# One product for the queries and keys of an attention group, with the keys copied up by DMA

### What is the reference?

```python
x = x + selective_scan_mixer(layer_norm(x))          # layer 0: mixer
h = layer_norm(layer_norm(x))                         # layer 0: attention, MLP, 4 gated experts
q, k, v = split(h @ in_w.T + in_b)                    # 12 heads of 16
ctx = softmax(q @ k.T / sqrt(16)) @ v
t = h0 + ctx @ out_w.T + out_b ; t = t + mlp(t) + experts(t)
...
q, k, v = split(layer_norm(x) @ w_qkv.T)              # layer 1: attention without bias
x = x + softmax(q @ k.T / sqrt(16)) @ v @ w_proj.T + b_proj
x = x + one_of_16_experts(layer_norm(x))              # layer 1
```

### What was edited?

The weights of queries and keys are interleaved: 16 rows of queries, then 16 rows of keys, for each of the 4 heads. One product (2 matmuls of the program in place of 4) and one ScalarE move then give both. Scores need the keys on the rows of the queries, so 4 DMAs for each group copy the 16 rows of keys of each head into a new tile `kT`. GpSimd fills the tile's other rows once (row 16 is one, the rest zero); the keys that now lie on the queries' rows 16 to 31 so meet a one and zeros, which adds the same number to all scores of a query. The first group of each attention has its keys projected by a second product, as there is no time for a copy. `pair` runs four groups ahead in place of three. The loads of the MLP's and of two experts' weights move behind or between the copies of keys on SyncE, and the transposes for images 2 and 3 one turn earlier (`SECOND`).

```diff
-SECOND = 2
+SECOND = 1
-        w_qk = sb("w_qk", [P, 2, 2 * HT, P])
+        w_qk = sb("w_qk", [P, 2, HT + 1, P])
+        kT = sb("kT", [P, QK, SEQ])
-        qkT = sb("qkT", [P, QK, 2, SEQ], F32, sbk)
+        qkT = sb("qkT", [P, QK, SEQ], F32, sbk)
# SyncE
+            def move_keys(c):
+                sp.wait_ge(s_qk, c + 1)
+                if c == 1:
+                    sp.wait_ge(s_kinit, 1)
+                for h in range(4):
+                    sp.dma_start(kT[32 * h:32 * h + HD, c % QK, :], qkT[32 * h + HD:32 * h + 2 * HD, c % QK, :]).then_inc(s_kmove[c % QK], 16)
...
+            move_keys(1)
+            move_keys(2)
             sp.wait_ge(s_x1, 4)
-            for dst, name in ((w1, "w1"), (w2, "w2"), (mb2, "mb2"), ...
+            for dst, name in ((mb2, "mb2"), ...
+            for c in range(3, GROUPS):
+                move_keys(c)
+                if c == 4:
+                    sp.dma_start(w1[:], d["w1"]).then_inc(s_mw, 16)
+                if c == 5:
+                    sp.dma_start(w2[:], d["w2"]).then_inc(s_mw, 16)
+                if 6 <= c < 10:
+                    experts_weights((c - 6) // 2, [c % 2])
...
+            for c in range(GROUPS + 1, 2 * GROUPS):
+                move_keys(c)
# GpSimd, ahead of the scan's products
+            pool.wait_ge(s_wB, 5 * 16)
+            pool.tensor_copy(kT[:], qkb[:, 0:1, HT:HT + 1].broadcast_to([P, QK, SEQ])).then_inc(s_kinit, 1)
# ScalarE, pair
-                    for i in range(2):
-                        act.activation(qkT[:, c % QK, i, :], ps[:, bank, i * SEQ:(i + 1) * SEQ], ACT.Identity, ...
+                    act.activation(qkT[:, c % QK, :], ps[:, bank, 0:SEQ], ACT.Identity, ...
+                    if c == first:
+                        act.activation(kT[:, c % QK, :], ps[:, bank, SEQ:2 * SEQ], ACT.Identity, ...
# TensorE
                 def pair(c, bank=5):
-                    if c >= first + HT:
-                        pe.wait_ge(s_p, 2 * (c - HT) + 1)
+                    if c >= first + QK:
+                        pe.wait_ge(s_p, 2 * (c - QK) + 1)
                     b, p = c // HT - st * NB, c % HT
-                    for i in range(2):
+                    for i, w in enumerate((p, HT) if c == first else (p,)):
                         for k in range(2):
-                            ins = pe.matmul(ps[:, bank, i * SEQ:(i + 1) * SEQ], w_qk[:, k, 2 * p + i, :],
+                            ins = pe.matmul(ps[:, bank, i * SEQ:(i + 1) * SEQ], w_qk[:, k, w, :],
                 def scores(c):
-                    pe.wait_ge(s_qk, 2 * c + 2)
+                    pe.wait_ge(s_qk, c + 1)
+                    if c == first:
+                        pe.wait_ge(s_kfirst, st + 1)
+                    else:
+                        pe.wait_ge(s_kmove[c % QK], keys_moved(c))
...
-                            ins = pe.matmul(ps[:, h, q * SEQ:(q + 1) * SEQ], qkT[r:r + 32, c % QK, 0, q * P:(q + 1) * P],
-                                            qkT[r:r + 32, c % QK, 1, :], start=True, stop=True)
+                            ins = pe.matmul(ps[:, h, q * SEQ:(q + 1) * SEQ], qkT[r:r + 32, c % QK, q * P:(q + 1) * P],
+                                            kT[r:r + 32, c % QK, :], start=True, stop=True)
# TensorE, the head and the loop
+                pe.wait_ge(s_qk, first + 3)
+                pair(first + 3, 4)
                 scores(first + 1)
                 for c in range(first, end):
                     turned_scores(c)
...
-                    if c + HT < end:
-                        pair(c + HT)
+                    if c + QK < end:
+                        pair(c + QK)
```

More of the change, by code:

```diff
@@ L83, in program @@
         wo0 = sb("wo0", [DI, C])
-        w_qk = sb("w_qk", [P, 2, 2 * HT, P])
+        w_qk = sb("w_qk", [P, 2, HT + 1, P])
         w_v = sb("w_v", [P, 2, C])
-        qkb = sb("qkb", [P, 2, 2 * HT])
+        qkb = sb("qkb", [P, 2, HT + 1])
+        kT = sb("kT", [P, QK, SEQ])
         vb = sb("vb", [P, C])
@@ L122, in program @@
         s_v, s_vaug = sem("s_v"), sem("s_vaug")
-        s_qkp, s_qk = sem("s_qkp"), sem("s_qk")
+        s_qkp, s_qk, s_kfirst, s_kinit = sem("s_qkp"), sem("s_qk"), sem("s_kfirst"), sem("s_kinit")
+        s_kmove = [sem(f"s_kmove{b}") for b in range(QK)]
         s_s, s_mx, s_fold, s_q2, s_t, s_p, s_pv = (sem("s_s"), sem("s_mx"), sem("s_fold"), sem("s_q2"), sem("s_t"), sem("s_p"),
@@ L272, in norm_turn, with keys_moved @@
             return (n if n < 3 else n - 1) * NQT + q
+        def keys_moved(c):
+            return 64 * len([m for m in range(c % QK, c + 1, QK) if m % GROUPS])
         def projected_in(it):
@@ L354, in _, with experts_weights @@
                                      parts[q * QC:(q + 1) * QC, part, :]).then_inc(done[q], 16)
+            def move_keys(c):
[4 more added lines that the diff above has]
+                    sp.dma_start(kT[32 * h:32 * h + HD, c % QK, :], qkT[32 * h + HD:32 * h + 2 * HD, c % QK, :]).then_inc(s_kmove[c % QK], 16)
+            def experts_weights(e, halves=range(2)):
+                for half in halves:
+                    dst, name = ((ew1, "ew1"), (ew2, "ew2"))[half]
+                    sp.dma_start(dst[:, e % 2], d[name][e]).then_inc(s_w2[e % 2], 16)
@@ L356, in _ @@
+            move_keys(1)
+            move_keys(2)
             sp.wait_ge(s_x1, 4)
-            for dst, name in ((w1, "w1"), (w2, "w2"), (mb2, "mb2"), (w_g, "w_g"), (eb2, "eb2"), (iota, "iota"), (w_rt, "w_rt"),
-                              (token_row, "token_row"), (hb, "hb"), (g_b, "g_b"), (rt_b, "rt_b")):
+            for dst, name in ((mb2, "mb2"), (w_g, "w_g"), (eb2, "eb2"), (iota, "iota"), (w_rt, "w_rt"), (token_row, "token_row"),
+                              (hb, "hb"), (g_b, "g_b"), (rt_b, "rt_b")):
@@ new lines, in _ @@
+            sp.wait_ge(s_ao, NB)
+            for dst, name in ((w_qk, "w_qk1"), (w_v, "w_v1"), (w_o, "w_o1")):
+                sp.dma_start(dst[:], d[name]).then_inc(s_wC, 16)
+            for dst, name in ((fw1, "fw1"), (fw2, "fw2"), (earlier, "earlier"), (first_of, "first_of")):
+                sp.dma_start(dst[:], d[name]).then_inc(s_w3, 16)
+            sp.dma_start(sorted_rows, d["blank_rows"]).then_inc(s_blank, 16)
+            for e in range(2, NE0):
+                sp.wait_ge(s_o, NT * e)
+                experts_weights(e)
@@ L636, in pair @@
                         act.wait_ge(s_wB, 5 * 16)
-                    for i in range(2):
-                        act.activation(qkT[:, c % QK, i, :], ps[:, bank, i * SEQ:(i + 1) * SEQ], ACT.Identity,
-                                       bias=qkb[:, st, 2 * (c % HT) + i:2 * (c % HT) + i + 1]).then_inc(s_qk, 1)
+                    act.activation(qkT[:, c % QK, :], ps[:, bank, 0:SEQ], ACT.Identity,
+                                   bias=qkb[:, st, c % HT:c % HT + 1]).then_inc(s_qk, 1)
+                    if c == first:
+                        if st == 0:
+                            act.wait_ge(s_kinit, 1)
+                        act.activation(kT[:, c % QK, :], ps[:, bank, SEQ:2 * SEQ], ACT.Identity,
+                                       bias=qkb[:, st, HT:HT + 1]).then_inc(s_kfirst, 1)
                 def values(q):
@@ L904, in less_maximum @@
                     dve.wait_ge(s_fold, c + 1)
-                    dve.tensor_tensor(qkT[:, c % QK, 0, :], qkT[:, c % QK, 0, :], ps[:, 0, 0:SEQ], ALU.add).then_inc(s_q2, 1)
+                    dve.tensor_tensor(qkT[:, c % QK, :], qkT[:, c % QK, :], ps[:, 0, 0:SEQ], ALU.add).then_inc(s_q2, 1)
                 def divisor(c):
@@ L1339, in turned_scores @@
                     pe.wait_ge(s_q2, c + 1)
-                    pe.wait_ge(s_qk, 2 * min(c + 2, end - 1) + 2)
+                    pe.wait_ge(s_qk, min(c + 3, end - 1) + 1)
                     if c == first:
@@ L1348, in turned_scores @@
                             r = 32 * h
-                            ins = pe.matmul(ps[:, 4 + h, kt * SEQ:(kt + 1) * SEQ], qkT[r:r + 32, c % QK, 1, kt * P:(kt + 1) * P],
-                                            qkT[r:r + 32, c % QK, 0, :], start=True, stop=True)
+                            ins = pe.matmul(ps[:, 4 + h, kt * SEQ:(kt + 1) * SEQ], kT[r:r + 32, c % QK, kt * P:(kt + 1) * P],
+                                            qkT[r:r + 32, c % QK, :], start=True, stop=True)
                     ins.then_inc(s_t, 1)
@@ L1385, in attention @@
                 pair(first + 2, 4)
-                pe.wait_ge(s_qk, 2 * (first + 2))
+                pe.wait_ge(s_qk, first + 2)
                 token_values(0)
@@ L1651, in heads_apart @@
     def heads_apart(w):
-        o = np.zeros((C, 2 * HT, 4, 32), f)
-        o[..., :HD] = w.T.reshape(C, 2, HT, 4, HD).transpose(0, 2, 1, 3, 4).reshape(C, 2 * HT, 4, HD)
-        return whole(o.reshape(C, -1)).reshape(P, 2, 2 * HT, P)
+        o = np.zeros((C, HT + 1, 4, 2, HD), f)
+        v = w.T.reshape(C, 2, HT, 4, HD)
+        o[:, :HT] = v.transpose(0, 2, 3, 1, 4)
+        o[:, HT, :, 0] = v[:, 1, 0]
```

(11 more changed lines are left out.)

### What did one profiled run look like?

The page is one execution under the profiler, slowest core; times in us unless marked ns, Lnnn a source line. Parts: engine busy times, 40 slices in busy tenths (PEclk is TensorE's granted clock), DMA queues, the critical chain, the costliest instruction groups (busy, mean ns, idle before and its releaser), DMA issues.

```text
span 721.2 us, 9557 instructions
## 1 busy us (share of the span) xinstructions
PE 628.6 (87%) x3573; PEld 393.5 (55%) x3574; DVE 433.9 (60%) x714; ACT 254.7 (35%) x352; POOL 219.6 (30%) x160
## 2 busy tenths in 40 slices
PE   5986986987877788999889989999998899779996
PEld 2351322322222276677548566676677576569895
DVE  4479999999999786677623411110024777752463
ACT  2555535544422224544431241212213454420110
POOL 2106975976966532011101000000000011114254
PEclk9997999999999999999999999899999999997998
DMA  6020020020110005000059501010000000002453
GB/s 207 0 49 18 20 47 4 16 48 6 30 30 0 0 13 188 2 1 1 1 157 275 203 1 66 0 66 0 1 1 1 1 1 1 2 1 86 117 161 103
DMA packets 18183, 34.73 MB, mean 48 GB/s; under 512 B 4328, under 2 KB 12670, under 8 KB 17838
## 3 DMA queue, kind: packets, MB, share of 16 engines
q1 hardware_dynamic: 16526, 30.34, 14.4%
q0 software_dynamic: 1616, 3.84, 1.5%
HBM read 25.61 MB, written 8.37 MB: 47 GB/s over the span
## 4 chain that ended last, share of the span: by engine, by line
PE 57%; DVE 23%; issue 10%; ACT 7%; POOL 1%; DMA 0%; DVEq 0%; ACTq 0%; POOLq 0%
PE ps L1444 10%; DVE hst L828 8%; PE ps L1425 8%; DVE ps L824 6%; PE ps L1308 5%; PE ps L1152 4%; PE ps L1428 4%; PE ps L1349 3%; PE ps L1360 3%; ACT pT L657 3%; PE ps L1587 2%; PE ps L1370 2%; PE ps L1606 2%; DVE nmx L899 2%; PE ps L1293 1%
## 5 line engine op out<-in xcount | busy, mean ns | idle before, releaser
L436 POOL TENSOR_TENSOR hC<-hst,Crep 128x1024 f32<-128x1024 f32 x48 | 113.3, 2363 | 72.7 <-DVE hst L828 68.3
L828 DVE TENSOR_TENSOR_SCAN hst<-dA,ps 128x512 f32<-128x512 f32 x96 | 117.2, 1221 | 7.2 <-ACT dA L588 1.4
L1241 PE MATMUL ps<-hC,gsum 128*96 128x512 f32 x192 | 100.9, 611 | 1.5 <-POOL hC L436 1.5
L423 POOL TENSOR_TENSOR rstd<-vare,neghalf 128x2 f32<-128x2 f32 (+1 forms) x24 | 18.9, 788 | 224.3 <-DVE vare L736 224.2
L588 ACT ACTIVATE dA<-ps,negA 128x1020 f32<-128x1020 f32 x48 | 53.3, 1110 | 90.1 <-PE ps L1224 80.9
L627 ACT ACTIVATE hid<-ps,hb 128x512 f32<-128x512 f32 x60 | 36.8, 687 | 107.7 <-PE ps L1428 107.7
L1012 DVE SCALAR_TENSOR_TENSOR xres<-ps,comb,xres 128x192 f32<-128x192 f32 x32 | 11.9, 413 | 99.2 <-PE ps L1444 99.2
L824 DVE TENSOR_TENSOR ps<-ps,Brep 128x512 f32<-128x512 f32 x96 | 65.0, 677 | 3.7 <-PE ps L1235 3.6
L1235 PE MATMUL ps<-u_stk,sel 96*128 96x512 bf16 x96 | 38.6, 404 | 32.0 <-DVE hst L828 31.9
L1444 PEld LDWEIGHTS ps<-ew,hid 128*128 128x128 f32 x384 | 62.3, 190 | 3.1 <-ACT hid L627 2.3
L1444 PE MATMUL ps<-ew,hid 128*128 128x192 f32 x384 | 63.8, 327 | 0.0
(11 more groups left out here) (227 smaller groups left out, 938.1 us busy)
## 6 DMA issues: line engine op xcount, KB each, us to landing
fw<-in_fw SPq DMA_DIRECT2D x2, 2688.0 KB, 20.7
ew<-in_ew SPq DMA_DIRECT2D x8, 576.0 KB, 4.6
sorted_rows<-in_blank_rows SPq DMA_DIRECT2D x1, 4427.5 KB, 36.8
d_stk<-d_parts SPq DMA_DIRECT2D x36, 64.0 KB, 2.0
u_stk<-u_parts SPq DMA_DIRECT2D x36, 64.0 KB, 2.0
xr<-sorted_rows SPq DMA_DIRECT2D x23, 96.5 KB, 2.0
xs<-sorted_rows SPq DMA_DIRECT2D x23, 96.0 KB, 2.0
w_qk<-in_w_qk SPq DMA_DIRECT2D x2, 768.0 KB, 5.2
```

What stands on the lines that cost most here:

```text
L436: pool.tensor_tensor(in_scan_order(hC[:, i % NH], k), as_scanned(hst[:, i % NH], k), as_scanned(Crep[:, k % 2], k), ALU.mult).then_inc(s_h ...
L828: dve.tensor_tensor_scan(hst[:, i % NH, half], dA[:, i % 2, 2 * hf:2 * hf + 2].rearrange("p b t -> p (b t)"), ps[:, 4 + hf, :], 0.0, ALU.m ...
L1241: pe.matmul(ps[0:DI, hf, :], gsum[:, i % NG, :], hC[:, i % NH, hf * HALF:(hf + 1) * HALF], start=False, stop=(i == NBLK - 1), skip_group_c ...
```

### What were the times without the change?

| | before |
|---|---|
| median of 3 runs (lowest to highest) | 723.23 us (721.49 to 726.71) |
| profiled execution: its own time, its span | 723.04 us, 721.2 us |
| busy: PE, PEld | 628.6 us (87%), 393.5 us (55%) |
| busy: DVE, ACT, POOL | 433.9 us (60%), 254.7 us (35%), 219.6 us (30%) |
| granted TensorE clock, mean | 0.964 of full speed |
| 290 to 346 us (most of the first attention): PE, DVE, ACT busy | 53.12, 41.66, 27.20 of 56 us |
| 548 to 625 us (the second attention): PE, DVE, ACT busy | 68.04, 57.12, 36.14 of 77 us |

### What was expected?

The prediction took TensorE to bound both attentions, VectorE close behind; 10 us from nine turns in each and 2 us at most from the heads made 10 to 12 us off, so 712 us, range 705 to 717.5 us.

### Faster or slower?

The kernel now needs 1.1% less time.

| | before | changed |
|---|---|---|
| first timing: median (lowest to highest) | 723.67 us (721.49 to 726.71), 4 runs | 714.90 us (714.15 to 716.16), 4 runs |
| ratio, 95% interval | | 0.9893 (0.9854 to 0.9932) |
| timed again: median (lowest to highest) | 722.04 us (718.36 to 725.86), 17 runs | 715.72 us (712.66 to 721.59), 12 runs |
| ratio, 95% interval | | 0.9923 (0.9895 to 0.9951) |
| first profiled execution: own time, span | 723.04 us, 721.2 us | 716.16 us, 714.4 us |

The kernel became faster by 6 to 9 us (8.8 us by the medians at first, 6.3 us when timed again). The page after has the projection's matmuls on line L1342 and VectorE's row maximum on L933 (part 5), and the copies of keys (part 6).

What follows compares the result with a forecast made beforehand.

Steps and rivals of the forecast that it cites:

- the 22 us of removed matmuls: In both attentions 22 of 24 pairs shrink from 8 to 4 matmul records: 88 go, about 22 us, not all expected.
- VectorE's cycle of about 5.3 us: In a plain attention turn, VectorE's path from one maximum to the next holds the turn at about 5.3 us, not 4.9.
- Nine turns in each attention at 0.55 us: In both attentions, nine turns each fall from 5.86 to about 5.3 us, 0.55 us a turn, 10 us together.
- The head of each attention: Each attention's head projects three groups in 24 records before, four in 20 after: about 1 us each, 2 us at most.
- Copies of keys too late (735 us): Key copies queue and land some 10 us after issue, each turn waits, about 735 us; slower by over 1% had chance 0.05.

### Why was the prediction nearly right, and where it missed?

The forecast was 712 us, 705 to 717.5 us; the kernel took 714.90 us at first and 715.72 us when timed again, against 723.67 and 722.04 us before. The gain is 1.1% by the first timing and 0.8% by the second, with intervals on both sides of 1%, so these runs leave open whether it is over 1%, to which the prediction gave 0.81.

**Main cause.** Halving the projection frees 0.86 us of TensorE (1.99 to 1.13 us) in each plain turn, that is, a pass of the attention's loop without transposes, products for values or an output projection; but in the first attention such a turn shortens by only 0.47 us (5.86 to 5.39 us), since VectorE's own cycle (row maximum, addition, shuffle, reciprocal) then sets the turn and TensorE waits for the maximum. This is shown, not argued: with VectorE's reciprocal cut from 1.75 to 0.55 us in both kernels, the changed one runs its plain turn in 5.00 us and takes 702.47 us, the one before stays at 5.87 us and takes 717.23 us, so the change is then worth 14 to 15 us (12.4 us in the second to ninth turns of both attentions, in place of 6.1 us). With the second product put back and the rest of the change kept, the time is 724.76 us: without the smaller product there is no gain.

**TensorE bounds the attention, and not all of the 22 us of removed matmuls comes.** Right. 88 matmul records went, and about 20 us of TensorE's busy time, for 6 to 9 us of the kernel's.

**VectorE's cycle of about 5.3 us, from one maximum to the next, limits a turn.** Right in mechanism, and in size for the plain turn of the first attention: it was put together from one turn of the trace before (2.23 us maximum, transpose, addition, 1.75 us reciprocal), and that turn measured 5.39 us.

**Nine turns in each attention at 0.55 us, 10 us.** This term was too large. Plain turns in the first attention gave 0.47 to 0.48 us, but turns with an output projection there gave 0.21 and 0.33 us (7.54 to 7.33, 7.53 to 7.20), and turns with values' products 0.20 to 0.38 us; the second and third turn, between which transposes moved, gave 0.85 us together. In the turns that gave less VectorE also adds an image or a bias, and with its reciprocal cut the turn with a projection falls further, to 6.74 us, so VectorE holds these too. In the second attention the gains lie further apart. Two turns behind an output projection gained nothing, 7.78 to 7.77 us and 6.48 to 6.48 us: VectorE takes a layer norm's statistics there, which held these turns in the kernel before already. This is the first of them, in the kernel before and then in the changed one:

```profile
592.95 0.62 DVE L728 BATCH_NORM_STATS2 stats<-trows 128x6 f32<-128x192 f32 x2
...
598.36 0.44 PE L1334 MATMUL ps<-ident,nmx 128*128 128x128 f32 x2 [0.82 <-DVE nmx L899]
```

```profile
584.41 0.62 DVE L762 BATCH_NORM_STATS2 stats<-trows 128x6 f32<-128x192 f32 x2
...
589.82 0.44 PE L1372 MATMUL ps<-ident,nmx 128*128 128x128 f32 x2 [1.69 <-DVE nmx L933]
```

The plain turn right behind it gave all of its 0.86 us, 5.87 to 5.01 us, and TensorE did not stand idle before its transpose there. Added up turn by turn, the nine turns brought 3.8 us in the first attention and 4.3 us in the second, 8.1 us in all. The step that failed is pricing all nine turns like the plain one.

**The turns behind the nine, at nothing.** The prediction left them out, and they gave back part of the gain. The tenth turn of the first attention took 4.97 us before and 6.45 us in the changed kernel, where it ran at half clock in both profiles; with useless matmuls filled in it took 5.24 us and with the second product put back 5.25 us, both at full clock. So about 0.3 us of the 1.5 us stands there at full clock too, and 1.2 us go with the clock. In the second attention the tenth and eleventh turns lost 2.0 us in the first profile (5.84 to 6.08 and 6.35 to 8.06 us, with half-clock matmuls) and nothing in the second.

**The head of each attention (the part ahead of its first turn), up to 2 us for both.** The heads brought 0.3 and 0.5 us (from the first projection to the first turned scores: 10.41 to 10.15 us and 12.29 to 11.75 us). TensorE's projection records there fell from 5.68 to 4.99 us in the first attention, not by the whole microsecond that four records were priced at, and a new wait of 0.16 us for ScalarE's move of the first keys took part of that back. So heads and nine turns shortened by 8.9 us, not by 10 to 12; with the turns behind them, the two attentions became 5.5 us shorter in the first profile and 7.4 us in the second.

**The clock, not in the sum.** The first profiles of the two kernels differ by 6.8 us of span, but by other stretches than the attentions alone. From a hidden-layer product of the MLP to the second attention's first projection, where both kernels have the same work, one took 544.60 - 373.28 = 171.32 us and the other 539.48 - 373.20 = 166.28 us. These are two windows in the work of the experts, first of the kernel before, then of the changed one (length, TensorE busy with the number of its instructions, granted clock, DMA share, GB/s):

```profile
448.00:456.00 8.00, 8.00 (x30) 0.88 0.01 2
456.00:464.00 8.00, 8.00 (x19) 0.70 0.00 0
```

```profile
448.00:456.00 8.00, 8.00 (x33) 1.00 0.01 2
456.00:464.00 8.00, 8.00 (x45) 1.00 0.00 0
```

The same eight matmul records of an expert took 6.60 us in the one and 3.70 us in the other, that is, for the most part at the lower of the two levels, 1.2 GHz, in the one and at 2.4 GHz in the other. The changed kernel lost such time in other places, in the tenth and eleventh turns told above. The Trainium skill, "TensorE: Matmul & The Clock Gate", Part 1, says that the same kernel measures different numbers of slow matmuls from run to run, depending on how the chip's monitoring falls on the kernel's start. The two profiles of the changed kernel agree in that the eleventh turn of its second attention took 8.06 us in one and 6.35 us in the other; no run here shows the reason. In the executions of the kernel before, the time followed the mean clock: 726.4 to 728.5 us at 0.952 to 0.956, 718.4 to 722.4 us at 0.968 to 0.974. The changed kernel had a median of 0.956 against 0.965. Straight lines through time and clock (36 and 16 executions) give 722.4 and 713.3 us at 0.965, a gain of 9.1 us, near the 8.9 us of heads and nine turns; that the medians differ by only 6 to 9 us would then be the clock's doing. This is argued, not shown: of the changed kernel's 16 executions only one reached 0.965. Why the mean clock is lower is open: filling the idle turns with useless matmuls took the slow turn out of the profile, but the time stayed at 715.05 us.

**Copies of keys too late (735 us), the way to the other side.** It did not come. The copies landed in 1.8 us in the median and 3.5 us at most, and no scores waited for a DMA: a group's keys, moved by ScalarE up to 327.68 us, were first read at 337.31 us, 9.6 us later, where the prediction counted on about 7 us. All that is left of the change without its smaller product costs 0 to 5 us taken together.

### What carries over to other kernels?

When work leaves the engine that bounds a loop, add up the next engine's whole cycle in that loop, with the hand-overs, before pricing the gain; then do it for each kind of turn, as turns in which the next engine has extra work had less to give than the plain one, down to nothing. A small copy by DMA that has two turns of room can replace a matmul, and here no matmul waited for one. Where only a few microseconds are at stake, compare many executions, and read gains off turns at the same granted clock rather than off two spans.

### What did the runs show of the hardware?

- VectorE's reciprocal is dear for its width: 128 x 256 took 1.75 us and 128 x 64 took 0.55 us, so 1.20 us for 192 columns or 6.3 ns each, where an addition over 256 columns, one operand in PSUM, took 0.42 us. The Trainium skill, "VectorE: DVE Perf Modes", "First, the fixed hardware budget", says that the reciprocal runs as an iterated division; the ratio in these rows agrees with that.
- Waits of TensorE do not bring the half clock with certainty: after waits of 1.20 and 0.74 us in the same turn, the kernel with the second product put back went on at full clock, where the changed kernel fell to half in both of its profiles. (Its turns ahead hold 4 projection records, those of the other kernel 8; what decides was not settled.)

The lines are of the kernel with the second product put back:

```profile
342.51 1.07 PE L1398 MATMUL ps<-pT,vaug 128*32 128x256 f32 x16 [1.20 <-ACT pT L690]
344.32 0.44 PE L1372 MATMUL ps<-ident,nmx 128*128 128x128 f32 x2 [0.74 <-DVE nmx L933]
344.69 1.15 PE L1387 MATMUL ps<-qkT,kT 32*128 32x256 f32 x16
```
